# Mixing the attention maps in 64x64 tiles of TensorE, two octets of queries at a time, with one bias operation behind both maxima

**Trace summary.** One profiled execution on the slowest core, in us unless ns is written; L12 is line 12 of the kernel. 1 busy time (PEld: TensorE's weight loads), 2 busy tenths in 40 slices (PEclk: granted clock), 3 DMA queues, 4 the chain that ended last, 5 costly groups with the idle time before them and its releaser, 6 DMA issues. The chain is left out here.

```text
span 5884.8 us, 134302 instructions
## 1 busy us (share of the span) xinstructions
PE 5540.6 (94%) x51718; PEld 3225.1 (55%) x51718; DVE 3744.2 (64%) x7017; ACT 3451.9 (59%) x5492; POOL 2473.7 (42%) x1525
## 2 busy tenths in 40 slices
PE   8715999999999999999999999999979999999999
PEld 5502555555555555555555555555546666666666
DVE  7774666666666666666666666666666555555554
ACT  2204676676667676666666666767654444444444
POOL 1232565555555555565556555656553000000000
PEclk9857999999999999999999999999989999999999
DMA  4526001000100100100100010010010000000000
GB/s 135 161 73 171 9 10 22 16 9 9 30 9 9 30 9 9 29 9 9 23 16 9 9 30 9 9 29 10 8 44 33 13 8 14 7 14 14 7 14 8
DMA packets 352209, 159.76 MB, mean 27 GB/s; under 512 B 291151, under 2 KB 332936, under 8 KB 346904
## 3 DMA queue, kind: packets, MB, share of 16 engines
q1 hardware_dynamic: 349640, 151.31, 10.8%
q0 software_dynamic: 1728, 6.29, 0.3%
q10 hardware_dynamic: 784, 1.41, 0.1%
HBM read 90.27 MB, written 51.90 MB: 24 GB/s over the span
## 5 line engine op out<-in xcount | busy, mean ns | idle before, releaser
L843 POOL TENSOR_TENSOR p_s_l<-p_dd,p_s_h 128x1024 f16<-128x1024 f32 x512 | 1091.9, 2133 | 1519.6 <-DVE p_s_h L971 1519.6
L908 ACT ACTIVATE p_p<-p_ps_a,p_bias 128x512 f32<-128x512 f32 x1024 | 695.4, 684 | 1153.2 <-DVE p_bias L984 971.8
L1088 PE MATMUL p_ps_a<-p_s_h,p_mix_h 128*128 128x512 f16 x3072 | 1172.5, 382 | 1.5 <-ACT p_p L908 1.5
L1089 PE MATMUL p_ps_a<-p_s_h,p_mix_l 128*128 128x512 f16 x3072 | 1168.1, 380 | 0.0
L1090 PE MATMUL p_ps_a<-p_s_l,p_mix_h 128*128 128x512 f16 x3072 | 1167.5, 380 | 0.0
L845 POOL TENSOR_TENSOR p_s_l<-p_gg,p_s_h 128x1024 f16<-128x1024 f32 x512 | 1095.8, 2140 | 25.6 <-ACT p_gg L896 25.6
L975 DVE TENSOR_REDUCE p_mx<-p_ps_a 128x1 f32<-128x512 f32 x1024 | 708.4, 692 | 306.0 <-PE p_ps_a L1090 245.2
L971 DVE CAST p_s_h<-p_dd 128x1024 f16<-128x1024 f32 x512 | 356.6, 697 | 789.1 <-ACT p_dd L886 789.1
L1600 PE MATMUL p_ps_y<-p_w,p_g_hi 128*128 128x256 f16 x4096 | 683.4, 273 | 20.2 <-DVE p_o L1502 13.1
L1582 PE MATMUL p_ps_h<-p_x_hi,p_w 128*128 128x512 f16 x2048 | 645.5, 387 | 0.0
L1002 DVE COPY p_pt<-p_ps_t 128x1024 f32<-128x1024 f32 x512 | 621.7, 1214 | 1.5 <-PE p_ps_t L1103 1.5
(11 more groups left out here) (169 smaller groups left out, 7211.7 us busy)
## 6 DMA issues: line engine op xcount, KB each, us to landing
p_q_bd<-parts_d SPq DMA_DIRECT2D x512, 64.0 KB, 2.4
qr_qt<-parts_d SPq DMA_DIRECT2D x32, 512.0 KB, 8.3
p_keys<-parts_d SPq DMA_DIRECT2D x64, 256.0 KB, 6.0
all_h<-p_hc SPq DMA_DIRECT2D x64, 128.0 KB, 2.1
v_d<-p_vs SPq DMA_DIRECT2D x64, 128.0 KB, 2.0
parts_d<-p_qt_hi SPq DMA_DIRECT2D x32, 256.0 KB, 3.3
parts_d<-p_qt_lo SPq DMA_DIRECT2D x32, 256.0 KB, 3.8
parts_d<-qr_hi SPq DMA_DIRECT2D x16, 512.0 KB, 5.7
```

Of the source, the lines that this page charges most:

```text
L843: nc.gpsimd.tensor_tensor(s_l[:, k, 1], dd[:], s_h[:, k, 1], ALU.subtract).then_inc(rl_done.sem, 1)
L908: nc.scalar.activation(p[:, g % 2, mh * 512:(mh + 1) * 512], ps_a[:, mh], ACT.Exp, scale=1 / MX, bias=bias[:, g % 2:g % 2 + 1], accum_out= ...
L1088: pe.matmul(ps_a[:, mh], mix_h[:, kind], s_h[:, k, kind, mh], start=(kind == 0), stop=False)
L1089: pe.matmul(ps_a[:, mh], mix_l[:, kind], s_h[:, k, kind, mh], start=False, stop=False)
```

**Starting point.**

| what | value |
|---|---|
| time, median of 3 (lowest to highest) | 5891.89 us (5889.4 to 5893.37) |
| the profiled execution: time / span | 5886.63 us / 5884.8 us |
| busy share of the span | PE 94%, DVE 64%, ACT 59%, POOL 42% |
| 2000 to 2400 us (inside attention) | PE 100%, ACT 70%, DVE 68%, POOL 60%, granted clock 1.00 |
| one step of 16 queries, inside a block | 6.72 us (2509.37 to 2516.09 us) |
| the first two steps of a block together | 18.50 us (2516.09 to 2534.59 us) |
| the whole block | 58.81 us (2516.09 to 2574.90 us) |
| maximum of a half, 128x512 (x1024) | 692 ns |
| `low_dots`, 128x1024 (x512) | 1215 ns |
| `weights_t`, 128x1024 (x512) | 1214 ns |
| scores, 128 rows x 32 columns, 512 moving: 16 for a kind and step | 8192 of each kind, in groups of four side by side |
| `weighted`, in the first step of a block | 3.70 us of PE |

**Task.**

```python
qgr, _ = jnp.linalg.qr(q)
kgr, _ = jnp.linalg.qr(k)
attn_grass = jnp.einsum('bhnd,bhmd->bhnm', qgr, kgr) ** 2 * grassman_scale
dots = jnp.einsum('bhnd,bhmd->bhnm', q, k)
attn_eucl = dots * scale
attn_riem = dots ** 2 * riem_scale
a = jnp.concatenate([attn_eucl, attn_riem, attn_grass], axis=1)   # 24 maps
a = (a - bn_mean) * inv + bn_beta
a = jnp.einsum('oc,bcnm->bonm', conv_w, a) + conv_b               # 24 maps mixed to 8
a = jax.nn.softmax(a, axis=-1)
out = jnp.einsum('bhnm,bhmd->bhnd', a, v)
```

**Patch.** The mixing matrix becomes 64x64: 8 heads x 8 queries. The lower and the upper 64 partitions of the features hold two octets of queries (x = 0, 1). Each of the nine products becomes four matmuls in the four 64x64 quarters of the array: two octets by two halves of the keys (`mh`), whose outputs lie in the lower and the upper 64 partitions of `ps_a`. A bank of `ps_a` now holds one octet with both halves of the keys, so that each half of the partitions has its own maximum and sum; they are joined once a block (`saved`, `part_weights`, `denominators`) and applied with the output (`spread` twice as large, `outputs` on both halves, `halves`). The mixing waits once for all exponentials of the step before, and both maxima wait for all of it. The bias is one operation for both octets. The four heads whose queries lie on the rows fill all 128 rows of a scores matmul, and so the high and low parts of keys and queries are multiplied apart: 12 matmuls for each half of the keys, where there were 8. `low_dots` stands ahead of both maxima; it stood between them.

```diff
@@ scores
-                        for part in range(2):
-                            for pair in range(4):
-                                last_mm = pe.matmul(ps[pair * 32:(pair + 1) * 32, mh],
-                                                    q_bd[:, g // 4, kind * 8 + part * 4 + pair].rearrange("p h m -> p (h m)")[:, g % 4::4],
-                                                    keys[:, kind, pair, mh * 512:(mh + 1) * 512], start=(part == 0),
-                                                    stop=(part == 1))
+                        for n, (qp, kp) in enumerate(((0, 0), (0, 1), (1, 0))):
+                            for x in range(2):
+                                for hq in range(2):
+                                    c = x * 2 + hq
+                                    last_mm = pe.matmul(ps[c * 32:(c + 1) * 32, mh],
+                                                        q_bd[:, g // 4, kind * 4 + qp * 2 + hq].rearrange("p h m -> p (h m)")[:, 2 * (g % 4) + x::8],
+                                                        keys[:, kind, hq, kp, mh * 512:(mh + 1) * 512], start=(n == 0), stop=(n == 2))
@@ mixed
-            def mixed(s, k, mh, start):
+            def mixed(s, k, start):
                 if not start:
-                    pe.wait_ge(p_done.sem, p_done.done(2 * s - 2 + mh))
-                for kind, low in enumerate((dl_done, rl_done, gl_done)):
-                    if mh == 0:
-                        pe.wait_ge(low.sem, low.done(s))
-                    pe.matmul(ps_a[:, mh], mix_h[:, kind], s_h[:, k, kind, mh], start=(kind == 0), stop=False)
-                    pe.matmul(ps_a[:, mh], mix_l[:, kind], s_h[:, k, kind, mh], start=False, stop=False)
-                    last_mm = pe.matmul(ps_a[:, mh], mix_h[:, kind], s_l[:, k, kind, mh], start=False, stop=(kind == 2))
+                    pe.wait_ge(p_done.sem, p_done.done(2 * s - 1))
+                pe.wait_ge(dl_done.sem, dl_done.done(s))
+                pe.wait_ge(rh_done.sem, rh_done.done(s))
+                pe.wait_ge(rl_done.sem, rl_done.done(s))
+                pe.wait_ge(gg_done.sem, gg_done.done(s))
+                pe.sem_inc(mix_gate, 1)
+                for n, (kind, w, f) in enumerate(((0, mix_h, s_h), (0, mix_l, s_h), (1, mix_h, s_h), (1, mix_l, s_h), (2, mix_h, s_h),
+                                                  (2, mix_l, s_h), (0, mix_h, s_l), (1, mix_h, s_l), (2, mix_h, s_l))):
+                    if n == 8:
+                        pe.wait_ge(gl_done.sem, gl_done.done(s))
+                        pe.sem_inc(mix_gate, 1)
+                    for x in range(2):
+                        for mh in range(2):
+                            last_mm = pe.matmul(ps_a[mh * 64:(mh + 1) * 64, x], w[x * 64:(x + 1) * 64, kind],
+                                                f[x * 64:(x + 1) * 64, k, kind, mh], start=(n == 0), stop=(n == 8))
                 last_mm.then_inc(mix_mm.sem, 1)
@@ maximum and shift
-            def maximum(s, g, mh):
-                dve.wait_ge(mix_mm.sem, mix_mm.done(2 * s + mh))
-                nc.vector.tensor_reduce(mx[:, g % 2, mh:mh + 1], ps_a[:, mh, :], AX_X, ALU.max).then_inc(mx_done.sem, 1)
+            def maximum(s, g, x):
+                dve.wait_ge(mix_mm.sem, mix_mm.done(s))
+                nc.vector.tensor_reduce(mx[:, g % 2, x:x + 1], ps_a[:, x], AX_X, ALU.max).then_inc(mx_done.sem, 1)
             def shift(s, g):
-                c = slice(g % 2, g % 2 + 1)
                 dve.wait_ge(mx_done.sem, mx_done.done(2 * s + 1))
-                nc.vector.tensor_scalar(mxc[:, c], mx[:, g % 2, 0:1], mx[:, g % 2, 1:2], const_x[:], ALU.max, ALU.add
-                                        ).then_inc(mxc_done.sem, 1)
-                dve.wait_ge(mxc_done.sem, mxc_done.done(s))
-                nc.vector.tensor_scalar(bias[:, c], mxc[:, c], -1 / MX, const[:], ALU.mult, ALU.add).then_inc(bias_done.sem, 1)
+                nc.vector.tensor_scalar(st[:, 0, g], mx[:, g % 2], -1 / MX, shift_c[:], ALU.mult, ALU.add).then_inc(bias_done.sem, 1)
@@ once a block: saved, denominators, weights_t, outputs
+            def saved(blk, s, after):
+                dve.wait_ge(p_done.sem, p_done.done(2 * s - 1))
...
+                nc.vector.tensor_copy(st_own[:], whole)
+                nc.vector.tensor_copy(st_other[0:64], whole[64:P])
+                nc.vector.tensor_copy(st_other[64:P], whole[0:64]).then_inc(st_saved.sem, 1)
+                dve.wait_ge(st_saved.sem, st_saved.done(blk))
+                nc.vector.tensor_tensor(apart[:], st_other[:, 0], st_own[:, 0], ALU.subtract).then_inc(small.sem, 1)
+                dve.wait_ge(small.sem, small.done(4 * blk))
+                nc.vector.tensor_scalar(lower[:, 0], apart[:], 0.0, None, ALU.min).then_inc(lower_done.sem, 1)
+                nc.vector.tensor_scalar(lower[:, 1], apart[:], -1.0, 0.0, ALU.mult, ALU.min).then_inc(lower_done.sem, 1)
+            def denominators(blk, after):
+                dve.wait_ge(part_w_done.sem, part_w_done.done(blk))
+                for k, sums in enumerate((st_own, st_other)):
+                    last = nc.vector.tensor_tensor(part_s[:, k], part_w[:, k], sums[:, 1], ALU.mult)
...
+                nc.vector.tensor_tensor(rden[:], part_w[:, 0], rtotal[:], ALU.mult).then_inc(rden_done.sem, 1)
-                nc.vector.tensor_copy(pt[:, :, :, g * GS:(g + 1) * GS], ps_t[:].rearrange("p t (o n) -> p t o n", o=H)
-                                      ).then_inc(pt_done.sem, 1)
+                nc.vector.tensor_copy(pt[:].rearrange("p t m o (g x n) -> p g x (t m o) n", x=2, n=OC)[:, g],
+                                      ps_t[:].rearrange("p (x t) (m n) -> p x (t m) n", x=2, n=OC)).then_inc(pt_done.sem, 1)
-                nc.vector.tensor_tensor(ot[:].rearrange("p c (f n i) -> p (c f) i n", f=2, n=GS),
+                nc.vector.tensor_tensor(ot2[:].rearrange("p c m (f n i) -> p (c m f) i n", f=2, n=OC),
...
@@ DVE's order in a step
+                    if g == 0 and not first:
+                        saved(blk - 1, s, True)
                     if more:
                         high_squares(s + 1, (g + 1) % 2, g or not first)
                     if g == 1 and not first:
-                        outputs(blk - 1)
+                        outputs(blk - 1, True)
                     if g == 2 and not first:
                         residual(blk - 1, True)
-                    maximum(s, g, 0)
                     if more:
                         low_dots(s + 1, (g + 1) % 2)
-                    maximum(s, g, 1)
+                    if g == 0 and not first:
+                        weights_t(s - 1, NG - 1, None)
+                    for x in range(2):
+                        maximum(s, g, x)
                     shift(s, g)
-                    if g or not first:
-                        weights_t(s - 1, (g - 1) % NG, blk if g == 1 and not first else None)
                     if g == 0 and not first:
-                        denominators(blk - 1, s, True)
+                        denominators(blk - 1, True)
+                    if g:
+                        weights_t(s - 1, g - 1, blk if g == 1 and not first else None)
```

More of the change, by code:

```diff
@@ L32 @@
 NG = P // GS
+OC = 8
 class Count:
@@ L689, in attention @@
         bn = m.sb("bn", [P, 5, 3])
-        mask = m.sb("mask", [P, GS])
+        mask = m.sb("mask", [P, 3, OC])
         conv_b = m.sb("conv_b", [P, 1])
@@ L711, in attention @@
         mx = m.sb("mx", [P, 2, 2])
[L712 to L720, removed]
+        st = m.sb("st", [P, 2, NG, 2])
+        st_own = m.sb("st_own", [P, 2, NG * 2])
+        st_other = m.sb("st_other", [P, 2, NG * 2])
+        apart = m.sb("apart", [P, NG * 2])
+        lower = m.sb("lower", [P, 2, NG * 2])
+        part_w = m.sb("part_w", [P, 2, NG * 2])
+        part_s = m.sb("part_s", [P, 2, NG * 2])
+        total = m.sb("total", [P, NG * 2])
+        rtotal = m.sb("rtotal", [P, NG * 2])
+        rden = m.sb("rden", [P, NG * 2])
+        p = m.sb("p", [P, 2, 2, 512])
+        pt = m.sb("pt", [P, 4, 2, H, P])
+        spread = m.sb("spread", [P, 2, NG * 2, OC])
+        rd = m.sb("rd", [P, 4, P])
+        ot2 = m.sb("ot2", [P, CK, 2, P])
         ot = m.sb("ot", [P, CK, P])
@@ L734, in attention @@
         shift_mm = m.count("shift_mm")
-        k_in = [m.count(f"k_in{kind}", 16 * 4) for kind in range(2)]
+        k_in = [m.count(f"k_in{kind}", 16 * 8) for kind in range(2)]
         v_in = m.count("v_in", 16)
@@ L756, in attention @@
         pt_done = m.count("pt_done")
-        total_done = m.count("total_done")
+        st_saved = m.count("st_saved")
+        lower_done = m.count("lower_done", 2)
+        part_w_done = m.count("part_w_done")
+        small = m.count("small")
         rden_done = m.count("rden_done")
@@ L760, in attention @@
         rd_done = m.count("rd_done")
+        ot2_done = m.count("ot2_done")
         ot_done = m.count("ot_done")
@@ L781, in queries @@
```

(110 more changed lines are left out.)

51 lines of the change are left out of this document (26 added, 25 removed).

**Effect.** New time over old: 1.061, so slower.

The changed kernel takes 6252.4 us (median of 4 runs, 6245.17 to 6255.72) against 5891.12 us: a ratio of 1.061, with a 95% interval of 1.059 to 1.063. The forecast was 5640 us.

A forecast was written before the change was run, and what follows sets the result against it. A loop through ACT and DVE, no longer PE, was to bound attention's step at 6.2 us. Six steps at about 37.3 us plus 17.5 for the first two gave 54.8 us a block, hence 5640 us, range 5550 to 5760.

The forecast's parts named there:

- The 64x64 mixing halves PE's mixing; the scores grow by half: PE's 16-query step in attention: mixing of 3.89 us saves 1.94 us, scores of 1.86 us cost about 0.9 more.
- the rival in which they don't: Row halves don't work at once: mixing stays 3.9 us, step 7.6 us, about 6340 us; slower of any kind had 0.11.
- A loop through ACT and DVE then sets the step, at 6.2 us: Attention step: conversion, `low_dots`, maxima, exponentials total 6.2 us against 6.72 before; PE would need 5.7 and idle about 0.5.
- One bias operation less saves 0.3 us: Second maximum to end of exponentials in a step: 2.62 us, less about 0.3 for the bias operation that is gone.
- The first two steps of a block take about 17.5 us: Block start, 18.5 us before: about 4 less mixing, nearly 2 more scores, plus joining halves and other extras.
- 5640 us in all: Whole kernel: a block takes 54.8 instead of 58.8 us, and 64 blocks save some 250 us.

**Why the prediction was wrong.**

**The main cause of the slowdown is the new bias operation, which waits for POOL.** It writes two elements per partition (128x2) where the kernel before wrote one. Its length is 227 ns when POOL is idle and 1685 ns in the median, because in six steps of eight (382 of 512) it is issued while POOL subtracts. In the step read it ends 0.02 us behind POOL (2530.97 and 2530.95). ACT's exponentials wait for it and PE's next mixing for them, so the whole excess is on the loop that sets the step: 7.54 us instead of 6.18. With the bias made in two one-element operations and nothing else changed, the kernel took 5829.9 us instead of 6252.4, and was 1.0% faster than the kernel before instead of 6.1% slower. Moving POOL's subtraction behind the untouched operation gave 5838.9 us. Giving the kernel before a useless second element cost it 339 us (6227.6). The Trainium skill, "SBUF — State Buffer", section "Who interferes with whom", states the rule: `tensor_scalar` can enter a mode with two ports, whose second pair is GpSimd's, and whichever engine starts first keeps that pair for its whole instruction. The traces agree, with 1.69 us beside a subtraction and 0.23 us without. The same skill, "VectorE: DVE Perf Modes", section "Mode 2×_2P", asks for one source and a destination in SBUF whose outermost dimension that isn't one is even (or odd and the same in both). The runs with one and with two elements fit that; longer or odd ones were not tried.

**The turn of PE's loop is a second cost.** A block went from 600 to 872 matmuls, and PE's instructions for it from about 80 KB (an estimate by the matmuls) to at most 117 KB. At the turn PE then stood still for 2.55 us, where the kernel before had no gap, and mostly mixed at half the clock behind it. With the loop written out 31 times beside the one-element bias, the time fell by a further 220 us, to 5609.5, although 7.80 MB of instructions were still moved instead of 9.67. The kernel before, with a loop body twice as long, showed the same pause (2.08 us) and took 5979.8 us instead of 5889.7. What PE waits for in the pause is inferred, since no row names it. What the low clock costs beside the pause is open: with POOL's subtraction behind the bias, the mixing after the pause ran at the full clock at nearly every turn, and that kernel still took 5838.9 us. The Trainium skill, "Runtime: NRT & Kernel Launch", section "Instruction fetch mechanics", gives PE a store of 128 KiB and says that a taken branch to a target outside the current window of two pages (of 16 KiB) waits for a fetch. A wait at the turn fits the traces. The window doesn't: the body of about 80 KB turned 62 times, and the whole program moved 0.57 MB of instructions. The 128 KiB are more than the 117 KB of the changed body and less than the 147 KB moved at a turn, so that these runs don't show which size decides. In the changed kernel itself writing out the loop gave back 160 us (6092.9), because part of the pause hid behind the wait for the bias.

Point by point:

- *The 64x64 mixing halves PE's mixing; the scores grow by half.* Right: 3.89 became 2.07 us, and one kind of scores 0.89 became 1.35. The four quarters of the array work side by side, and the rival in which they don't (about 6340 us) is refuted, although its time came nearer to the measured one than the forecast did.
- *A loop through ACT and DVE then sets the step, at 6.2 us.* Right as a chain, and its size too once the bias doesn't wait: 6.18 us measured in the steps read with one-element operations. It is this loop that made a slow operation of 256 numbers so expensive: nothing in it had slack.
- *One bias operation less saves 0.3 us.* This is the step that failed, and it alone turned the gain into a loss. Two operations of 0.28 and 0.21 us became one of 1.69, so the term was wrong in sign: a loss of about 1.2 us a step, in six steps of eight. I took the new operation's length from its one-element neighbours and did not ask whether another width uses another port, nor what POOL was doing then, though its subtraction stood in the same stretch of the timeline.
- *The first two steps of a block take about 17.5 us.* With the loop written out and the one-element bias they took 17.76 us, from the start of the first mixing to that of the third (2534.98 to 2552.74), so the estimate of the work was sound. What failed is a term that it put at nothing: the turn of PE's loop. With one-element operations a block took 58.14 us with the turn and 54.23 without. This step was wrong by enough to matter by itself: with the bias in one-element operations and the loop as it was, the kernel took 5829.9 us, still above the range of 5550 to 5760.
- *5640 us in all.* The measured time is 612 us above it: 422 go with the bias in one-element operations, a further 220 with the loop written out beside it, and the kernel of 5609.5 us that is left lies 0.5% below the forecast. The model of the work was good; the forecast failed on two costs outside it, which no row of the kernel before showed, since that kernel paid neither.

**What to carry to other kernels.**

Before merging small VectorE operations, look at whether GpSimd works at the same moment, and keep operations on the critical chain in a form that doesn't wait for it: here two operations of one element (0.34 us together) beat one of two (1.69 us). When a change adds instructions inside a loop, compare the page's instruction traffic before and after; if it jumps, look at the first instruction behind the loop's turn, and write the loop out if there is a pause. The traffic by itself is only a sign: written out, the loop moved nearly as much and didn't pause. A loss can be blamed on the largest part of a change when the smallest one causes it, so take each part away alone.

**What the runs showed of the hardware.**

- A two-element `tensor_scalar` in SBUF took 227 to 232 ns in all 512 cases of the kernel in which POOL was kept from working beside it. Beside POOL's subtraction it took 1.69 us in the changed kernel and 1.57 in the kernel before, and ended with POOL. A copy of 32 elements, 0.18 us without POOL, took 0.67 in the median where it was issued towards the end of POOL's subtraction. One-element operations took 201 to 216 ns in all 1024 cases, with POOL at work or not.
- Four 64x64 matmuls of 512 columns, one in each quarter of the array, go through PE in about the time of one 128x128 matmul: four more of them begin every 0.21 to 0.22 us, and the 18 of 128x128 took 3.89 us, 0.216 each.
- PE turned a loop of about 80 KB of instructions (an estimate) without traffic. Loops whose turns moved 147 and 177 KB paused PE for 2.55 and 2.08 us at the turn. The first of them holds 117 KB a block; where between 80 and 117 KB the limit lies was not measured. Written out 31 times, with one-element bias operations, the same code was moved without pauses.
- After the pause of 2.55 us the granted clock was 0.50 through nearly the whole mixing, 3.66 us instead of 2.07. After a pause of 2.24 us in the kernel with POOL's subtraction behind the bias it was 1.00. After the 1.63 us waits inside a block the mixing ran at full clock as well.
